# Moving the feed-forward fills to the score banks, pairing two transposes, and running both rounds of scores ahead of the weighted sums

**Trace summary.** One profiled execution on the slowest core, in us unless ns is written; L12 is line 12 of the kernel. 1 busy time (PEld: TensorE's weight loads), 2 busy tenths in 40 slices (PEclk: granted clock), 3 DMA queues, 4 the chain that ended last, 5 costly groups with the idle time before them and its releaser, 6 DMA issues.

```text
span 3726.3 us, 175219 instructions
## 1 busy us (share of the span) xinstructions
PE 3440.7 (92%) x72227; PEld 2589.2 (69%) x72227; DVE 2920.8 (78%) x8497; ACT 2782.3 (75%) x10046; POOL 2371.4 (64%) x3082
## 2 busy tenths in 40 slices
PE   5999999999999999999768999999999999999997
PEld 4777776777777777776446777777777776777775
DVE  6887887887887888886457887887887887887884
ACT  3887887887887787787226887787887887887884
POOL 6775775675675676675006766766766765775662
PEclk9999999999999999999788999999999999999998
DMA  3001001000100100100001001001001001000000
GB/s 85 16 13 26 20 10 31 19 12 20 30 10 20 27 14 21 27 13 9 3 6 38 11 17 30 13 16 28 17 16 29 16 17 27 18 16 10 10 10 16
DMA packets 167544, 73.28 MB, mean 20 GB/s; under 512 B 117720, under 2 KB 164320, under 8 KB 166752
## 3 DMA queue, kind: packets, MB, share of 16 engines
q1 hardware_dynamic: 166752, 62.07, 6.8%
HBM read 35.81 MB, written 1.05 MB: 10 GB/s over the span
## 4 chain that ended last, share of the span: by engine, by line
PE 40%; ACT 26%; issue 13%; POOL 11%; DVE 10%; DMA 0%; SPq 0%; POOLq 0%; DVEq 0%; ACTq 0%
ACT PR L748 13%; PE b_v L656 8%; PE b_s L580 5%; PE b_out L619 5%; POOL QKR L431 4%; PE b_t L548 3%; PE b_qk L506 3%; ACT SQ L757 3%; PE b_qk L643 2%; PE b_s L600 2%; PE b_pt L534 2%; ACT GS L801 2%; ACT VR L732 2%; POOL QKR L438 2%; DVE b_s L885 2%
## 5 line engine op out<-in xcount | busy, mean ns | idle before, releaser
L748 ACT ACTIVATE PR<-b_s,BIAS,RN 128x64 f32<-128x64 f32 x3072 | 1214.6, 425 | 77.7 <-DVE BIAS L889 70.9
L431 POOL TENSOR_TENSOR QKR<-QKC,QKS 128x512 f32<-128x512 f32 x768 | 984.0, 1281 | 14.6 <-DVE QKS L912 12.3
L732 ACT ACTIVATE VR<-b_v 128x512 f32<-128x512 f32 x724 | 449.9, 621 | 561.6 <-PE b_v L656 561.6
L656 PE MATMUL b_v<-WVO,XTF 128*32 128x128 f32 x24576 | 832.8, 275 | 3.6 <-issue 2.0
L656 PEld LDWEIGHTS b_v<-WVO,XTF 128*32 128x32 f32 x24576 | 649.2, 110 | 127.8 <-issue 99.8
L425 POOL TENSOR_TENSOR PR<-PR,RSUM 128x256 f32<-128x256 f32 x768 | 473.1, 616 | 409.8 <-DVE RSUM L981 409.0
L748 ACT ACTIVATION_READ_ACCUMULATOR PR<-b_s,BIAS,RN 128x1 f32 x3072 | 694.5, 226 | 0.0
L910 DVE TENSOR_TENSOR QKC<-b_qk,TABC 128x512 f32<-128x512 f32 x768 | 527.4, 687 | 119.8 <-ACT SQ L757 61.6
L757 ACT ACTIVATE SQ<-b_qk 128x512 f32<-128x512 f32 x768 | 484.0, 630 | 75.4 <-PE b_qk L508 75.2
L442 POOL TENSOR_TENSOR XTL<-XTF,XTH 128x128 fp32r<-128x128 f32 x192 | 88.0, 458 | 686.3 <-ACT XTH L784 578.6
L948 DVE TENSOR_REDUCE SS<-SQ 128x8 f32<-128x512 f32 x768 | 519.0, 676 | 0.0
(11 more groups left out here) (143 smaller groups left out, 6007.6 us busy)
## 6 DMA issues: line engine op xcount, KB each, us to landing
WQR<-wqkv SPq DMA_DIRECT2D x48, 256.0 KB, 3.1
XSA<-X SPq DMA_DIRECT2D x384, 32.0 KB
XSA<-X SPq DMA_DIRECT2D x384, 31.8 KB
WVT<-wvt SPq DMA_DIRECT2D x12, 512.0 KB, 4.6
WO<-wo SPq DMA_DIRECT2D x12, 512.0 KB, 5.7
XSA<-X SPq DMA_DIRECT2D x336, 0.2 KB
W<-w SPq DMA_DIRECT2D x12, 341.0 KB, 3.2
W<-w SPq DMA_DIRECT2D x12, 128.0 KB
```

The costliest lines, as they stand in the source:

```text
L431: pool.tensor_tensor(QKR[:, n % QKR_RING, :], QKC[:, n % 2, :], QKS[:, n % 2, :], ALU.add).then_inc(rot_added, 1)
L656: last = mm(VPS[i * WIN:(i + 1) * WIN, w * P:(w + 1) * P], XTF[:, T % XTF_RING, w * WIN:(w + 1) * WIN], WVO[:, i, g, :], start=True, stop= ...
L732: A(VR[:, (s // GROUPS) % 2, s % GROUPS, :], VPS[:, :], ACT.Copy).then_inc(v_ready, 1)
L748: e = A(PR[:, s % 4, :, i, :], S2[:, s % 2, i * KEYS:(i + 1) * KEYS].rearrange("p (a b) -> p a b", a=2), ACT.Exp, bias=BIAS[:, s % 2, i:i ...
```

**Starting point.**

| | before |
|---|---|
| time, median of 3 | 3731.04 us (3729.94 to 3732.82) |
| the profiled execution | 3728.12 us, its span 3726.3 us |
| TensorE (PE) busy | 3440.7 us, 92% |
| VectorE (DVE) busy | 2920.8 us, 78% |
| ScalarE (ACT) busy | 2782.3 us, 75% |
| GpSimd (POOL) busy | 2371.4 us, 64% |
| chain that ended last, by engine | PE 40%, ACT 26%, issue 13%, POOL 11%, DVE 10% |
| mask matmuls of the scores (L600) waiting for exponentials | 56.4 us, 153 times |

**Reference program.**

```python
def attn_layer(x, Wqkv, qs, ksc, Wo):
    q, k, v = split(x @ Wqkv)               # 16 heads of 64
    q, k = l2norm(q) * qs, l2norm(k) * ksc  # then rotary tables on both
    out = local_attention(q, k, v)          # 32 queries against 64 keys, masked softmax
    return out @ Wo
def ffn_layer(x, g, bln, W1, b1, W2, b2):
    hg = (layernorm(x) * g + bln) @ W1 + b1   # hidden 2 x 341
    a, gate = split(hg)
    return a * gelu(gate) @ W2 + b2
...
for i in range(6):
    x = attn_layer(shift_tokens(x), ...) + x
    x = ffn_layer(shift_tokens(x), ...) + x
```

**Modification.** The fills of `up` move from a b_qk bank to the b_s bank of the slot's parity, and only to even slots in the usual block; they stand behind the values. The joined weights move to b_t. Two transposes of the normalised tile are made in one slot rather than one. Both rounds of scores stand behind each other, ahead of the weighted sums. On VectorE the reading of a fill moves towards the end of the slot, and the marker after the joined weights' copy goes. The end of a half comes three slots earlier.

```diff
-USUAL = dict(stats=(21, 25, 29, 33), rstd=(36,), newton=(37,), xn=(38, 38), xnT=(39, 40, 43, 44), xnh=(45,), xnl=(46,),
-             up=(47, 48, 49, 52, 53, 54), gelu=(50,), down=(58, 62, 66, 70))
+USUAL = dict(stats=(21, 25, 29, 33), rstd=(36,), newton=(37,), xn=(38, 38), xnT=(39, 40), xnh=(41,), xnl=(42,),
+             up=(46, 48, 50, 52, 54, 56), gelu=(50,), down=(58, 62, 66, 70))
...
-FIRST, END = -4, SLOTS + 34
+FIRST, END = -4, SLOTS + 31
...
@@ TensorE: queries and keys
                     if n >= 2:
                         pe.wait_ge(rotprod_done, N(n) - 1)
-                    if m > FIRST and has_fill(h, m - 1):
-                        pe.wait_ge(fill_read, FILL[h, m - 1])
...
-                        last = tr(MISC, XN[:, i, :], IDF[:, :])
+                        for k in range(2):
+                            last = tr(PTB[:, (2 + k) * P:(3 + k) * P], XN[:, i + k, :], IDF[:, :])
...
@@ TensorE: transposes of queries and keys
+                    if wvo_item(m - 1) is not None:
+                        pe.wait_ge(fill_read, FILL[h, m - 1])
...
@@ TensorE: scores, weighted sums, fills, values
+                    if up_item(m - 1) is not None:
+                        pe.wait_ge(fill_read, FILL[h, m - 1])
                     for b in range(2):
                         mm(S2[:, b, 0:GH * KEYS], IDB[:, :], MASK[:, kind, :], start=True, stop=False, skip_group_check=True)
                     scores(s, 0).then_inc(scores_half, 1)
+
+                if pair:
+                    s = m - LAG_S
+                    pe.wait_ge(scores_half, N(s) // 2 + 1)
+                    scores(s, 1).then_inc(scores_done, 1)
 
                 s = m - LAG_AV
                 if slot_active(s):
...
-                if pair:
-                    s = m - LAG_S
-                    pe.wait_ge(scores_half, N(s) // 2 + 1)
-                    scores(s, 1).then_inc(scores_done, 1)
-
                 if wi is not None:
-                    bank_free()
+                    if slot_active(m - LAG_T):
+                        pe.wait_ge(qkT_ready, N(m - LAG_T) + 1)
...
                     joined(0).then_inc(wvo_half, 1)
+                s = m - LAG_V
+                if slot_active(s):
...
+                    last.then_inc(v_done, 1)
+
                 u = up_item(m)
                 if u is not None:
-                    bank_free()
+                    pe.wait_ge(exp_done, N(min(m - LAG_EXP, SLOTS - 1)) + 1)
+                    if bank_read(h, m):
+                        pe.wait_ge(fill_read, bank_read(h, m))
...
-                    mm(bank, wh, XNH[:, :], start=True, stop=False)
-                    mm(bank, wh, XNL[:, :], start=False, stop=False)
-                    mm(bank, wl, XNH[:, :], start=False, stop=True).then_inc(fill_done, 1)
-
-                s = m - LAG_V
-                if slot_active(s):
...
-                    last.then_inc(v_done, 1)
+                    mm(S2[:, m % 2, :], wh, XNH[:, :], start=True, stop=False)
+                    mm(S2[:, m % 2, :], wh, XNL[:, :], start=False, stop=False)
+                    mm(S2[:, m % 2, :], wl, XNH[:, :], start=False, stop=True).then_inc(fill_done, 1)
...
@@ VectorE: this block moves from ahead of the reciprocals to behind the statistics
+                u = up_item(m)
+                if u is not None:
...
+                    dve.wait_ge(fill_done, FILL[h, m])
+                    made, bias = S2[:, m % 2, :], B1[:, k, l, part:part + 1]
...
+                wi = wvo_item(m)
+                if wi is not None:
+                    l, g = wi
+                    dve.wait_ge(fill_done, FILL[h, m])
+                    dve.tensor_copy(WVO[:, :, g, :], TPS_[:, :].rearrange("p (i c) -> p i c", i=GH)).then_inc(fill_read, 1)
```

More of the change, by code:

```diff
@@ L44 @@
 QKR_RING, XTF_RING, WQ_RING = 7, 5, 2 * GROUPS
-USUAL = dict(stats=(21, 25, 29, 33), rstd=(36,), newton=(37,), xn=(38, 38), xnT=(39, 40, 43, 44), xnh=(45,), xnl=(46,),
-             up=(47, 48, 49, 52, 53, 54), gelu=(50,), down=(58, 62, 66, 70))
+USUAL = dict(stats=(21, 25, 29, 33), rstd=(36,), newton=(37,), xn=(38, 38), xnT=(39, 40), xnh=(41,), xnl=(42,),
+             up=(46, 48, 50, 52, 54, 56), gelu=(50,), down=(58, 62, 66, 70))
 BLOCK_21 = dict(USUAL, down=(57, 58, 61, 62))
-BLOCK_22 = dict(USUAL, up=(47, 48, 49, 51, 52, 53), down=(55, 56, 57, 58))
-BLOCK_23 = dict(stats=(20, 24, 28, 32), rstd=(33,), newton=(33,), xn=(34, 34), xnT=(35, 36, 37, 38), xnh=(38,), xnl=(39,),
-                up=(39, 40, 41, 43, 44, 45), gelu=(42,), down=(46, 47, 48, 49))
+BLOCK_22 = dict(USUAL, up=(46, 47, 48, 49, 50, 51), gelu=(48,), down=(53, 54, 55, 56))
+BLOCK_23 = dict(stats=(20, 24, 28, 32), rstd=(33,), newton=(33,), xn=(33, 34), xnT=(34, 35), xnh=(35,), xnl=(35,),
+                up=(37, 38, 39, 40, 41, 42), gelu=(39,), down=(43, 44, 45, 46))
 WVO_AT, WVLOAD_AT, TAB_AT, W1_AT, ROWS_AT = 10, 15, 37, 40, 6
 WQHI_AT, WQLO_AT, WQLOAD_AT = (20, 28, 36, 44), (22, 30, 38, 46), (12, 20, 28, 36)
-FIRST, END = -4, SLOTS + 34
+FIRST, END = -4, SLOTS + 31
 NEG = -1.0e30
@@ L97, in xn_item @@
 def xn_item(m):
-    for i in range(CT):
+    for i in range(CT // 2):
         b = block_at(m, "xnT", i)
         if b is not None:
-            return b, i
+            return b, 2 * i
 def down_item(m):
@@ L145, with bank_read @@
 SEG, FILL = running(has_segment), running(has_fill)
+def bank_read(h, m):
+    return max((FILL[h, k] for k in range(FIRST, m) if k % 2 == m % 2 and up_item(k) is not None), default=0)
 def fills(B, k):
@@ L262, in build @@
         wq_high = sem("wq_high"); wq_ready = sem("wq_ready"); w1_high = sem("w1_high"); w1_ready = sem("w1_ready")
-        wvo_half = sem("wvo_half"); scores_half = sem("scores_half"); wvo_ready = sem("wvo_ready"); tab_ready = sem("tab_ready")
+        wvo_half = sem("wvo_half"); scores_half = sem("scores_half"); tab_ready = sem("tab_ready")
         xT_full = sem("xT_full"); xT_high = sem("xT_high"); xT_low = sem("xT_low")
@@ L350, in slot @@
                     L = h * LAYERS + l
-                    sp.wait_ge(wvo_ready, GROUPS * (L + 1))
+                    sp.wait_ge(fill_read, FILL[h, LAYER * l + WVO_AT + GROUPS - 1])
                     load_wv(L + 1)
@@ L549, in slot @@
                     last.then_inc(rotT_done, 1)
[L551 to L557, removed]
                 wi = wvo_item(m)
@@ L565, in joined @@
                         q, i = 2 * g + pr, 2 * hh + pr
-                        last = mm(bank[:, i * P:(i + 1) * P], WVT[dims, q, :], WO[dims, q, :], start=True, stop=True, skip_group_check=True)
+                        last = mm(TPS_[:, i * P:(i + 1) * P], WVT[dims, q, :], WO[dims, q, :], start=True, stop=True, skip_group_check=True)
                     return last
@@ L632, in slot @@
                     joined(0).then_inc(wvo_half, 1)
+                s = m - LAG_V
+                if slot_active(s):
+                    l, T, g = s // LAYER, s // GROUPS, s % GROUPS
+                    if s >= 1:
+                        pe.wait_ge(v_ready, N(s))
+                    if s % LAYER < GROUPS:
+                        pe.wait_ge(fill_read, FILL[h, LAYER * l + WVO_AT + g])
+                    for w in range(WINS):
+                        for i in range(GH):
+                            last = mm(VPS[i * WIN:(i + 1) * WIN, w * P:(w + 1) * P], XTF[:, T % XTF_RING, w * WIN:(w + 1) * WIN], WVO[:, i, g, :],
+                                      start=True, stop=True, skip_group_check=True)
+                    last.then_inc(v_done, 1)
                 u = up_item(m)
                 if u is not None:
-                    bank_free()
+                    pe.wait_ge(exp_done, N(min(m - LAG_EXP, SLOTS - 1)) + 1)
+                    if bank_read(h, m):
+                        pe.wait_ge(fill_read, bank_read(h, m))
                     b, k, part = u
@@ L794, in slot @@
                 if b is not None:
-                    act.wait_ge(xnT_ready, CT * (h * HBLOCKS + b) + CT)
+                    act.wait_ge(xnT_ready, 2 * (h * HBLOCKS + b) + 2)
+                    if h or b:
+                        act.wait_ge(fill_done, fills(h * HBLOCKS + b - 1, 5))
                     A(XNH[:, :], XN[:, :, :].rearrange("p a b -> p (a b)"), ACT.Copy).then_inc(xn_high, 1)
@@ L924, in slot @@
                             dve.wait_ge(const_in, 16 * CONST_LOADS)
-                        dve.tensor_scalar(XN[:, i, :], MISC, LNG[:, l:l + 1], LNB[:, l:l + 1], ALU.mult, ALU.add).then_inc(xnT_ready, 1)
+                        for k in range(2):
+                            last = dve.tensor_scalar(XN[:, i + k, :], PTB[:, (2 + k) * P:(3 + k) * P], LNG[:, l:l + 1], LNB[:, l:l + 1], ALU.mult, ALU.add)
+                        last.then_inc(xnT_ready, 1)
                     d = down_item(m)
@@ L954, in slot @@
                     dve.tensor_scalar(SSC[:, T % 2, :, :], SS[:, T % 2, :, :], 1e-24, None, ALU.max).then_inc(rn_guard, 1)
[L956 to L974, removed]
                 s = m - LAG_SUM
@@ L1014, in slot @@
```

(14 more changed lines are left out.)

**Predicted.** TensorE, busy 92% of the span, was taken to bound the slots. Gains of about 165 us (fill place, waits, tail slots) less 77 us for the second round of scores left about 90 us: 3640 us, between 3585 and 3705.

**Effect.** The kernel now needs 4.0% less time.

The changed kernel takes 3575.22 us (median of 4 runs, 3572.11 to 3589.27) against 3730.49 us before (median of 4). The ratio is 0.9597, 95% interval 0.9579 to 0.9616: 155 us, or 4.0%, faster.

The account below looks back on a forecast made before the run.

Parts of the forecast that it names:

- the price of putting both rounds of scores behind each other: TensorE, second round of scores: an exposed wait of 0.2 us in 384 pairs, 77 us lost.
- the gain of a fill's place: Fill moved behind the values: about 0.35 us saved per even-slot fill, 0.1 us per odd one, 65 us.
- fills in even slots leave ScalarE room: Slot pairs: six of eight hold one fill each, leaving ScalarE room; two stay bound by it; no size given.
- The 1.16 us: Fill ahead of the values, even slot: weighted sums to values takes 1.63 us with it, 0.47 us without.
- the 0.8 us for a fill behind the values: Estimated cost of a fill standing between the values and the next slot's queries: 0.8 us.
- The waits removed for the joined weights: Queries no longer share a bank with the joined weights: 48.0 us of waiting for their marker falls away.
- The 24.2 us of fills waiting for rotary products: Fills leave the queries' bank: 24.2 us of their waiting for rotary products falls away.
- The ends of the halves: Six tail slots cut, three per half: some 15 us gained.
- a little: Unsized deduction from the 77 us, for the weighted sums now running straight into the values.
- The gains together: Fill place, removed waits and cut tail slots: together about 165 us.
- The way to the other side: VectorE stalls on the fill, delaying the next pair's rotary products, maxima, exponentials: with exposed second round about 3780 us; slower 0.10.

**Why the prediction was wrong.**

The forecast was 3640 us, between 3585 and 3705 us; the kernel took 3575.22 us, faster than the range. The direction was right. Of the steps, one gain was given no size, one was taken at the face value of a wait, the price of putting both rounds of scores behind each other was taken three times too high, and the gain of a fill's place was right for an even slot only by errors that cancel.

The main cause of the measured outcome is where the six fills of a block stand (a fill is three matmuls of the feed-forward's first product). It has two halves:

- Spread over the pairs. The prediction noted that fills in even slots leave ScalarE room, and set no time against it. In the kernel before, with the six fills moved from three even and three odd slots to six even ones (and the paired transposes that allow this), still ahead of the values and in the old banks, the time fell by 79 us to 3647.75 us. In a pair without a fill TensorE waited for the exponentials, and a fill in an odd slot delayed the values that ScalarE starts from. With one fill in each of six even slots, the masks' waits for exponentials fell from 56.4 to 20.9 us and the fills' waits for rotary products from 24.2 to 7.2 us. This is the step that failed outright: a gain of 79 us, put at nothing.
- Place and bank within the slot. The prediction priced it at 0.35 us for an even fill and 0.1 us for an odd one, 65 us in all. The changed kernel with the weighted sums put back between the two rounds of scores took 3549.46 us, 98 us less than the kernel before with the new places alone. Between these two lie the fill's place and bank, VectorE's later reading of it, the other bank of the joined weights (the products of value and output weights) and the three slots cut from each half. The joined weights' bank was worth 9 us by itself and the cut slots some 4 us, so that place and bank have some 85 us. The step from the weighted sums to the next queries with a fill fell from a mean of 2.57 us with the new places alone to 2.34 us, and the queries behind a fill are another 0.1 us shorter to their second matmul: 0.33 us for each of the 254 fills in slots with queries, or 84 us. The mechanism was right, but all of these fills have it, not half, since none stands in an odd slot now. Place and bank need each other: put ahead of the values again in the changed kernel, in the new bank, the fill cost 119 us; put behind the values in the queries' bank, with the new places, the kernel took 3835.26 us.

That 0.35 us for an even fill came out at 0.33 us was luck in part. The 1.16 us that the prediction read for a fill ahead of the values, without the queries behind it, hold some 0.16 us of waiting for the rotary products (0.73 us from the weighted sums to the fill, where 0.57 us were seen without a wait), as the weight load in that slot shows:

```profile
952.09 0.19 PEld L643 LDWEIGHTS b_qk<-XNH,W1H 128*128 128x128 f32 x1 [0.35 <-DVE QKS L912]
```

These waits were counted a second time among the waits that go. Against it, the 0.8 us for a fill behind the values, which was measured so, leaves out that the queries behind it get 0.1 us shorter.

Why the fill costs less behind the values is seen in the steps between groups. In the view a group's mode stands as the rows and columns of the array that one matmul uses: `128*32` for weighted sums and values, `64*32` for scores, `128*128` for fills and queries. From the weighted sums to the values, in one mode, the step was 0.46 us; to a fill it was 0.58 us, and to the second round of scores 0.57 us. From the fill's last matmul to the values it was 0.33 us, against 0.23 us to queries in its own mode. A fill ahead of the values makes two more such changes in its slot. The weight loads show them as idle time: 0.20 us ahead of a fill behind the values, none ahead of the queries behind that fill, and, with the fill ahead of the values, 0.36 us ahead of the values. Weight loads after:

```profile
986.43 0.89 PEld L643 LDWEIGHTS b_v<-WVO,XTF 128*32 128x32 f32 x32
987.53 0.19 PEld L659 LDWEIGHTS b_s<-XNH,W1H 128*128 128x128 f32 x1 [0.20 <-issue]
...
988.10 0.19 PEld L509 LDWEIGHTS b_qk<-WQH,XTH 128*128 128x128 f32 x1
```

and with the fill put ahead of the values again:

```profile
985.06 0.19 PEld L646 LDWEIGHTS b_s<-XNH,W1H 128*128 128x128 f32 x1 [0.20 <-issue]
...
985.95 0.81 PEld L659 LDWEIGHTS b_v<-WVO,XTF 128*32 128x32 f32 x32 [0.36 <-issue]
```

The Trainium skill says in "TensorEngine Tiling (Array Packing)", section "Key Properties", that changing the tiling mode drains the engine, while changing only the tile does not. The traces agree, with some 0.1 us more from one group to the next at each of these changes; that the drain is what costs it was not tried by itself.

The waits removed for the joined weights, 48.0 us, were counted in full. With the joined weights' bank changed alone, the kernel took 9 us less: 21.2 us returned as a wait for ScalarE's copy of the keys, 9 us more were waited for exponentials, and behind some of the new waits TensorE ran at 1.2 GHz, 17 us in all. The 24.2 us of fills waiting for rotary products were counted for the bank; 17 of them went with the new places alone, and in the new bank 17.1 us of waiting for exponentials came in. The ends of the halves, counted at 15 us, gave 12 us, 8 of them with the new places alone and no slot cut.

The price of both rounds of scores behind each other was put at 77 us: the second round waits for the first, 0.2 us in 384 pairs, "less a little". With this order undone in the changed kernel 26 us came back, and the same order made alone in the kernel before cost 40 us. The wait itself was sized right, 0.22 us. The step that failed is "a little": weighted sums and values, now next to each other and in one mode, follow each other in 0.43 us in the mean where it had been 0.57 us from the weighted sums to the second round. That returns 0.14 of the 0.22 us, and 0.08 us a pair is left.

The gains together were forecast at 165 us and measured at 177 us (79 and 98), so their total was nearly right by terms that were not: too much for the joined weights, too little for place and bank, nothing for the spread. Of the 65 us between forecast and outcome, 51 us are the price.

The way to the other side that the prediction named, VectorE stalled on the fill so that biases and exponentials come late, did not show: VectorE does wait for fills (144.4 and 99.4 us at the two reading instructions), but no longer than before (179.9 and 102.0 us), and the exponentials' waiting for biases halved, from 70.9 to 34.5 us.

What stays open: the fill's bank and its place were not priced apart, since each needs the other, and VectorE's later reading of the fill was not tried alone. The paired transposes were not run without the new places. The two pairs of a block that lost a transpose and never held a fill changed by less than 0.1 us each, so little of the 79 us can be theirs.

**What to carry to other kernels.**

- Where two engines alternate on a critical path in a fixed rhythm, look for the stretch in which the busier one waits, and put loose work there, one piece a period. Here two pieces in one period and none in the next cost more than one in each, with the same work on every engine: 79 us of 3727.
- The price of work between two others is the difference of the whole step, from what stood ahead of it to what stands behind it, with it and without. When something is taken out from between two groups, also read what the two groups cost next to each other: a wait of 0.22 us was there, and 0.14 us of it came back in the next step.
- A wait on the path tells the most that its removal alone is likely to give: 48.0 us of one wait were worth 9 us, because other waits grew by some 30 us and part of the time ran at a lower clock.

**What was not expected of the hardware.**

- A second round of matmuls that waits by semaphore for the first one's end starts 0.61 us behind the first round's start, where weighted sums that do not wait start after 0.39 us. This appears as idle time of the weight loads (120.4 us, 383 times) rather than of the matmuls, whose modelled ends cover it: the changed kernel's matmuls show 7.4 us of it in 42 waits.
- A fill, three matmuls that stream 512 columns each, adds 0.80 us from the weighted sums to the next queries when it stands between the values and these queries (2.25 against 1.45 us), and the queries then need 0.23 us to their second matmul. Between the weighted sums and the values, without any wait, it adds 1.03 us (2.48 against 1.45 us), and the queries need 0.34 us.
- Where TensorE waited 1.40 us for ScalarE's copy of the keys ahead of joined weights, with their bank changed alone, its granted clock fell three times from 2.4 to 1.2 GHz for 3.4 to 6.8 us; the kernel before, with the joined weights in the queries' bank, has no such stretch in its slots at those places.
